# Edge softmax: destinations turned ahead of the scans, and the carries' penalties made by GpSimd

### Which function is being tuned?

```python
def gatv2(x, src, dst, Ws, bs, Wd, bd, attn):
    H, D = attn.shape
    fs = (x @ Ws + bs).reshape(-1, H, D)
    fd = (x @ Wd + bd).reshape(-1, H, D)
    e = jax.nn.leaky_relu(fs[src] + fd[dst], 0.2)
    logits = jnp.einsum('ehd,hd->eh', e, attn)
    m = jax.ops.segment_max(logits, dst, num_segments=N)
    ex = jnp.exp(logits - m[dst])
    denom = jax.ops.segment_sum(ex, dst, num_segments=N)
    alpha = ex / denom[dst]
    out = jax.ops.segment_sum(alpha[:, :, None] * fs[src], dst, num_segments=N)
    return jax.nn.elu(out)
h = gatv2(x, src, dst, W1s, b1s, W1d, b1d, attn1).reshape(N, DIM)
h = layer_norm(h + x, ln1_w, ln1_b)
out = gatv2(h, src, dst, Wos, bos, Wod, bod, attno).reshape(N, DIM)
return layer_norm(out, lno_w, lno_b)
```

### Which lines change?

The transposes of the destinations (`sides` 2 and 3) are issued ahead of those of the maxima (0 and 1) and have semaphores of their own. ScalarE copies the turned destinations out of PSUM, behind the penalties' copies and (in the second run) the fills of `R.sums`. VectorE waits for that copy ahead of its first scans and makes the two comparisons there. GpSimd makes the penalties from them, behind what it already did in this stage; VectorE waits for them ahead of the two short scans. VectorE's own copy out of PSUM has two rows in place of four.

```diff
--- before.py
+++ after.py
@@ -735,6 +735,7 @@
         psR, psC = banks[0:heads, 4:8, :], banks[:, 0, :]
         s_v, s_turn, s_side, s_rows, s_carry, s_back = (c.sem(x) for x in ("v", "turn", "side", "rows", "carry", "back"))
         s_exp, s_exped, s_ret, s_retd = c.sem("exp"), c.sem("exped"), c.sem("ret"), c.sem("retd")
+        s_limit, s_limits, s_read, s_row, s_joins, s_same_ends, s_p = (c.sem(x) for x in ("limit", "limits", "read", "row", "joins", "same_ends", "p"))
         s_same, s_pen, s_empty, s_blank, s_numbers, s_turns = c.sem("same"), c.sem("pen"), c.sem("empty"), c.sem("blank"), c.sem("numbers"), c.sem("turns")
         if summed:
             numbers, turn = c.sb("numbers", [P, TILES]), c.sb("turn", [VQ, 4, TILES])
@@ -759,8 +760,15 @@
                     t = nc.tensor.transpose(banks[0:VQ, n // 4, n % 4 * P:(n % 4 + 1) * P], R.L[:, h, q * VQ:(q + 1) * VQ], R.ident[:])
                     if n % 4 == 3:
                         t.then_inc(s_turn, 1)
+            pe.wait_ge(s_limit, 1)
+            for j in range(2, 4):
+                if j == 2:
+                    pe.wait_ge(s_read, 1)
+                for q in range(4):
+                    last = nc.tensor.transpose(psR[:, j, q * VQ:(q + 1) * VQ], sides[:, q, j, :], R.ident[0:VQ, 0:VQ])
+            last.then_inc(s_limits, 1)
             pe.wait_ge(s_side, 1)
-            for j in range(4):
+            for j in range(2):
                 for q in range(4):
                     last = nc.tensor.transpose(psR[:, j, q * VQ:(q + 1) * VQ], sides[:, q, j, :], R.ident[0:VQ, 0:VQ])
             last.then_inc(s_rows, 1)
@@ -789,6 +797,8 @@
             if summed:
                 for b in range(NB):
                     nc.scalar.activation(R.sums[:, b].rearrange("p (c i) -> p c i", c=NB), bcast(R.ident[:], 1, NB), ACT.Copy, scale=0.0).then_inc(s_empty, 1)
+            act.wait_ge(s_limits, 1)
+            nc.scalar.copy(rowsd[:, 2:4], psR[:, 2:4, 0:NEAR_VISITS]).then_inc(s_row, 1)
             for q in range(4):
                 act.wait_ge(s_exp, q + 1)
                 nc.scalar.activation(S[:, q, :, 1:P + 1], S[:, q, :, 1:P + 1], ACT.Exp, scale=-1.0).then_inc(s_exped, 1)
@@ -808,6 +818,17 @@
                 nc.gpsimd.memset(strip[:], 0.0).then_inc(s_strip, 1)
                 pool.wait_ge(s_strip, 1)
                 nc.gpsimd.tensor_copy(strip[:, ROWS - P:ROWS], R.ident[:]).then_inc(s_strip, 1)
+            chain = Chain(pool, s_p)
+            whole, cont = a[:, 0, :], a[:, 1, :]
+            T1 = NEAR_VISITS - 1
+            pool.wait_ge(s_same_ends, 1)
+            nc.gpsimd.tensor_scalar(a[:, 2, 0:T1], cont[:, 0:T1], -NEG, NEG, ALU.mult, ALU.add)
+            nc.gpsimd.memset(a[:, 3, 0:1], 0.0)
+            nc.gpsimd.tensor_tensor(a[:, 3, 1:NEAR_VISITS], whole[:, 1:NEAR_VISITS], cont[:, 0:T1], ALU.mult)
+            chain(nc.gpsimd.tensor_tensor(a[:, 4, 0:NEAR_VISITS], whole, cont, ALU.mult))
+            chain(nc.gpsimd.tensor_scalar(a[:, 3:5, :], a[:, 3:5, :], -NEG, NEG, ALU.mult, ALU.add))
+            pool.sem_inc(s_joins, 1)
+
         @block.vector
         def _(dve):
             chain = Chain(dve, s_v)
@@ -838,7 +859,9 @@
             chain(nc.vector.memset(S[:, :, :, P + 1:W], NEG))
             for q in range(4):
                 nc.vector.tensor_copy(sides[:, q, 2, :], R.ends[:, 0, q, 1:2].broadcast_to([VQ, heads]))
-                nc.vector.tensor_copy(sides[:, q, 3, :], R.ends[:, 0, q, P:P + 1].broadcast_to([VQ, heads]))
+                last = nc.vector.tensor_copy(sides[:, q, 3, :], R.ends[:, 0, q, P:P + 1].broadcast_to([VQ, heads]))
+            chain(last)
+            dve.sem_inc(s_limit, 1)
             if summed:
                 dve.wait_ge(s_numbers, 1)
                 for q in range(4):
@@ -849,6 +872,14 @@
                 less = bcast(lost[:, n * 4 // heads, :], 1, 4) if heads > 1 else lost[:]
                 last = nc.vector.tensor_tensor(to, banks[0:VQ, n, :].rearrange("p (a b) -> p a b", a=4), less, ALU.add)
             chain(last)
+            dve.sem_inc(s_read, 1)
+            dfirst, dlast = rowsd[:, 2, :], rowsd[:, 3, :]
+            T1 = NEAR_VISITS - 1
+            dve.wait_ge(s_row, 1)
+            nc.vector.tensor_tensor(a[:, 0, :], dfirst, dlast, ALU.is_equal)
+            nc.vector.memset(a[:, 1, T1:NEAR_VISITS], 0.0)
+            chain(nc.vector.tensor_tensor(a[:, 1, 0:T1], dfirst[:, 1:NEAR_VISITS], dlast[:, 0:T1], ALU.is_equal))
+            dve.sem_inc(s_same_ends, 1)
             dve.wait_ge(s_pen, 4)
             it = scans()
             for q in it:
@@ -860,19 +891,9 @@
                 nc.vector.memset(R.counts[:], 0).then_inc(s_blank, 1)
 
             dve.wait_ge(s_rows, 1)
-            chain(nc.vector.tensor_copy(rowsd[:], psR[:, :, 0:NEAR_VISITS]))
-            last, first, dfirst, dlast = (rowsd[:, j, :] for j in range(4))
-            whole, cont, nocont = a[:, 0, :], a[:, 1, :], a[:, 2, :]
-            T1 = NEAR_VISITS - 1
-
-            nc.vector.tensor_tensor(whole, dfirst, dlast, ALU.is_equal)
-            nc.vector.tensor_tensor(cont[:, 0:T1], dfirst[:, 1:NEAR_VISITS], dlast[:, 0:T1], ALU.is_equal)
-            chain(nc.vector.memset(cont[:, T1:NEAR_VISITS], 0.0))
-            chain(nc.vector.tensor_scalar(nocont[:, 0:T1], cont[:, 0:T1], -NEG, NEG, ALU.mult, ALU.add))
-            nc.vector.tensor_tensor(a[:, 3, 1:NEAR_VISITS], whole[:, 1:NEAR_VISITS], cont[:, 0:T1], ALU.mult)
-            nc.vector.tensor_tensor(a[:, 4, 0:NEAR_VISITS], whole, cont, ALU.mult)
-            chain(nc.vector.memset(a[:, 3, 0:1], 0.0))
-            chain(nc.vector.tensor_scalar(a[:, 3:5, :], a[:, 3:5, :], -NEG, NEG, ALU.mult, ALU.add))
+            chain(nc.vector.tensor_copy(rowsd[:, 0:2], psR[:, 0:2, 0:NEAR_VISITS]))
+            last, first = (rowsd[:, j, :] for j in range(2))
+            dve.wait_ge(s_joins, 1)
             nc.vector.tensor_tensor_scan(seen[:, 0, :], a[:, 3, :], last, NEG, ALU.add, ALU.max)
             chain(nc.vector.tensor_tensor_scan(seen[:, 1, ::-1], a[:, 4, ::-1], first[:, ::-1], NEG, ALU.add, ALU.max))
             nc.vector.memset(carry[:, 0, 0:1], NEG)
```

### What does the profiler show before the change?

The page is one execution under the profiler, slowest core; times in us unless marked ns, Lnnn a source line. Parts: engine busy times, 40 slices in busy tenths (PEclk is TensorE's granted clock), DMA queues, the critical chain, the costliest instruction groups (busy, mean ns, idle before and its releaser), DMA issues. The chain is left out here.

```text
span 3972.7 us, 73505 instructions
## 1 busy us (share of the span) xinstructions
PE 3579.0 (90%) x18975; PEld 2486.6 (63%) x18976; DVE 2338.2 (59%) x8246; ACT 1492.3 (38%) x4487; POOL 1332.8 (34%) x1380
## 2 busy tenths in 40 slices
PE   6979999679999798999767689998989988999998
PEld 4657777445555456777566654434557757788886
DVE  5459999978888767999889966501142241111110
ACT  0137777558888422222277724301021001111111
POOL 0146666347777016777466630000000000111110
PEclk9989999879999898999899999999999998999999
DMA  3268888558888328999587730018100029336261
GB/s 119 74 187 293 292 294 291 179 173 293 293 294 292 119 73 288 323 321 323 188 281 215 215 117 0 0 48 318 51 28 0 28 79 355 85 83 223 49 238 43
DMA packets 190279, 711.89 MB, mean 179 GB/s; under 512 B 30133, under 2 KB 52581, under 8 KB 189813
## 3 DMA queue, kind: packets, MB, share of 16 engines
q0 software_dynamic: 108608, 502.39, 39.3%
q1 hardware_dynamic: 81396, 208.22, 14.4%
q10 hardware_dynamic: 192, 0.25, 0.0%
HBM read 777.87 MB, written 33.04 MB: 204 GB/s over the span
## 5 line engine op out<-in xcount | busy, mean ns | idle before, releaser
L700 PE MATMUL l_psZ<-X,ident 128*128 128x396 f32 (+3 forms) x2656 | 807.9, 426 | 0.0
L636 POOL DMA_INDIRECT X<-fs,near_src x664 | 627.8, 946 | 333.7 <-DVE l_psZ L657 301.2
L700 PEld LDWEIGHTS l_psZ<-X,ident 128*128 128x128 f32 x2656 | 497.8, 190 | 185.8 <-issue 2.2
L697 PE MATMUL l_psZ<-fd,l_spread 128*128 x1328 | 450.8, 420 | 48.7 <-ACT l_spread L613 48.7
L984 PE MATMUL a_psO<-a_g,a_sel 128*128 128x396 f32 (+1 forms) x1328 | 458.6, 503 | 12.5 <-DVE a_g L940 11.5
L922 POOL DMA_INDIRECT a_g<-fs,pair_src x332 | 356.1, 1073 | 176.8 <-issue 99.0
L967 ACT ACTIVATE a_g<-a_g,L 128x99 f32<-128x99 f32 x1328 | 373.7, 364 | 95.3 <-DMA a_g<-fs,pair_src 94.3
L984 PEld LDWEIGHTS a_psO<-a_g,a_sel 128*128 128x128 f32 x1328 | 238.0, 190 | 232.7 <-issue 70.6
L2523 PEld LDWEIGHTS r_psH<-r_rowsT,ew_w 128*128 128x128 f32 x2916 | 332.1, 193 | 8.4 <-issue 1.5
L2523 PE MATMUL r_psH<-r_rowsT,ew_w 128*128 128x128 f32 x2916 | 332.4, 276 | 1.1 <-DVE r_rowsT L2481 1.1
L663 DVE SCALAR_TENSOR_TENSOR l_zr<-l_psZ,l_attn 128x99 f32<-128x99 f32 x1660 | 323.8, 255 | 0.0
(11 more groups left out here) (506 smaller groups left out, 5460.3 us busy)
## 6 DMA issues: line engine op xcount, KB each, us to landing
ew_w<-in_L_ffn_w SPq DMA_DIRECT2D x54, 3456.0 KB
l_dsts<-near_rows SPq DMA_DIRECT2D x166, 128.0 KB, 5.4
room<-in_L_ffn_w SPq DMA_DIRECT2D x8, 2304.0 KB
hw_w<-in_L_ffn_w SPq DMA_DIRECT2D x24, 576.0 KB
X<-fs,near_src POOLq DMA_INDIRECT x664, 5.3
H<-in_L_ffn_b SPq DMA_DIRECT2D x27, 384.0 KB
X<-in_x SPq DMA_DIRECT2D x2, 3456.0 KB
a_g<-fs,pair_src POOLq DMA_INDIRECT x332, 4.7
```

Of the source, the lines that this page charges most:

```text
L636: nc.gpsimd.indirect_dma_start(out=g[:, n % RING, :], out_offset=None, in_=fs, in_offset=bass.IndirectOffsetOnAxis(ap=R.near_src[:, n:n + ...
L697: nc.tensor.matmul(psZ[k][:, a, 0:half], spread[:, j // 4, k, :], R.fd[:, ds(b, 1), lo:hi].squeeze(1), start=True, stop=True)
L700: last = nc.tensor.matmul(psZ[k][:, a, 0:hi - lo], R.ident[:], g[:, j, lo:hi], start=False, stop=True, skip_group_check=True)
```

### How long did it take before?

| | before |
|---|---|
| median of 3 runs | 3970.8 us (3970.36 to 3980.03) |
| the profiled execution's own time | 3974.78 us |
| its span in the profile | 3972.7 us |
| TensorE busy | 3579.0 us (90%) |
| VectorE (DVE) busy | 2338.2 us (59%) |
| ScalarE (ACT) busy | 1492.3 us (38%) |
| GpSimd (POOL) busy | 1332.8 us (34%) |

### What did the forecast say?

Each softmax was taken as a serial stage between barriers, set by its VectorE chain: 14 us lost in the second and 1.5 us gained in the first make 12.5 us slower, 3983 us, range 3979 to 3987.

### Did it help?

The kernel needs nearly the same time, 0.38% more.

| | before | after |
|---|---|---|
| median | 3972.25 us (8 runs, 3970.36 to 3980.98) | 3990.14 us (8 runs, 3985.88 to 3992.99) |
| the profiled execution's own time | 3974.78 us | 3992.77 us |
| its span in the profile | 3972.7 us | 3990.8 us |
| first softmax, in the profile | 73.61 us | 74.13 us |
| second softmax, in the profile | 33.69 us | 46.13 us |

The kernel is slower: the ratio of the times is 1.0038, with a 95% interval of 1.0027 to 1.0049, which is 10.7 to 19.5 us. A softmax is measured from its first instruction to the first one of a compute engine in the next stage.

A forecast was written before the change was run, and what follows sets the result against it.

The forecast's parts named there:

- The main cause: Second softmax: VectorE's scans wait for ScalarE's copy behind its fills, 11.1 us later; with GpSimd's penalties behind casts, 14 us lost.
- GpSimd's term: Second softmax: penalties start behind ten casts, at 1986.4, and take about 4 us, so the carry scan starts near 1990.4.
- The first softmax: First softmax: scans wait about 3.2 us, 4.7 us are saved behind them, so 1.5 us net gain.
- way to the other side: Second softmax: if ScalarE's copy were served before its fills end, both layers would gain about 1 us together, 3970 us.
- VectorE's idle microseconds: Second softmax: these may shrink behind the long wait, which would take 1 to 2 us off.
- the last one: Whole kernel: 14 us lost in the second softmax and 1.5 us gained in the first sum to 12.5 us slower, 3983 us.

### Why the prediction had the direction right and the time wrong

The prediction said 3983 us, 3979 to 3987, slower with a chance of 0.54. The kernel took 3990.14, against 3972.25 before.

**The main cause was named rightly.** VectorE, which sets the time of the second softmax, was made to wait for two results whose makers had other work ahead of them in program order. ScalarE's copy of the turned destinations stood behind 11.7 us of fills, so the first scans came 10.9 us later. (11.1 were forecast, though the terms given for it, the end of the fills, 0.7 and 1.0 us, add up to 10.9.) GpSimd's penalties stood behind ten casts, which cost 1.5 us more. The stage grew from 33.69 to 46.13 us. With the copy moved ahead of the fills the stage took 38.70 us and the kernel was only 5.9 us slower than before; with the penalties ahead of the casts too, the stage took 34.75 us and the kernel could not be told from the kernel before (ratio 1.0005, 0.9996 to 1.0015).

**GpSimd's term was too large.** The forecast gave the casts 3.4 us, as in the kernel before, and the penalties 4 us, so 14.2 us lost in the stage; it lost 12.4. The casts took 2.44 us, with VectorE idle beside most of them, and the penalties 3.1 us.

**The first softmax was sized with the wrong sign.** The forecast was 1.5 us gained, from 3.2 lost ahead of the scans and 4.7 saved behind them. The saving was 4.6 and the loss 3.5, but the forecast had GpSimd's penalties hidden beside the scans, and they were not free: a scan of 2.32 us took up to 2.89 beside them, 1.5 us in all, and the stage took 0.5 us longer. With the penalties made by VectorE every scan took 2.32 us again, and the 1.7 us of penalties came back on VectorE: nothing gained either way. With the change in the first softmax alone the kernel was 1.0003 times the kernel before (0.9994 to 1.0012). These two errors of 1.8 and 2.0 us cancelled by luck: the two softmaxes lost 13.0 us, 12.5 were forecast. The same pricing upsets the forecast's way to the other side, a gain of 1 us if ScalarE's copy were served early: with copy and penalties both moved ahead, the two softmaxes were still 1.6 us longer than before.

**VectorE's idle microseconds did not shrink.** The forecast said that those of the second softmax might, behind the long wait; the 1.5 us ahead of the clearing of the counts stood in every profile, with the change and without it (1.51 or 1.52 us).

**The step that failed is the last one: what the two softmaxes lose was taken for the whole difference, laid on one base time, with the rest of the kernel put at no change.** The stages themselves lost 13.0 us in both profiles of the changed kernel, close to the 12.5 forecast. But the base of 3970.8 us was the median of three runs. Eight runs gave 3972.25, single ones lay between 3970.36 and 3980.98, wider than the range of 8 us, and in two later timings the median was 3975.83 and 3975.26, from which the forecast's own 12.5 us would have ended near 3988. And the rest of the kernel moves: its length was 3865.40 and 3869.40 us in two profiles of the kernel before, 3870.53 and 3866.38 in two of the changed one. It went with TensorE's granted clock. Of eight profiles, of both kernels and edited ones, the five with 207 to 216 us at 1.2 GHz outside the softmaxes had a rest of 3864.9 to 3866.4 us, the three with 220 to 228 us one of 3869.4 to 3870.6, and either kernel stood in both groups. The forecast had no term for that. Of the 6.8 us by which 3990.14 lies above the forecast's 3970.8 + 12.5, the base makes 1.5 and the two stages 0.5; the other 4.9 lie outside the two softmaxes.

**What stays open** is a part of the distance. For the four edited kernels the stages and the medians agree to 1 us: 5.5 and 5.9 with the copy moved first, 1.6 and 1.9 with copy and penalties first, 9.8 and 10.8 with the penalties on VectorE, 0.5 and 0.8 with the change in the first softmax alone. For the full change the medians stood 17.9 and 17.0 us apart in two timings and the means 15.1 and 15.7, where the stages show 13.0. The intervals (10.7 to 19.5 and 11.9 to 23 us) hold 13, so scatter is enough to explain the 2 to 5 us that remain. That they are nothing but scatter is not shown.

### What carries over to other kernels?

Work handed to an idle engine is paid for where the engine's program lets it run: look at what stands ahead of it in that engine's order, and at what that in turn waits for, in each place where the function is called, since the second call here had fills and casts that the first had not. And a few microseconds of work that GpSimd does beside VectorE's scans are not hidden, since the scans grow by some of it (1.5 us in the first softmax); once the waits were mended, the change still gained nothing. Before a forecast of 0.3% is made, the base wants more than three runs, and the range at least the width of their scatter.

### What did the runs show of the hardware?

VectorE and GpSimd slowed each other, and they seemed to take turns by whole instructions. In the first softmax of the changed kernel, GpSimd's tensor_scalar of 331 elements started with a scan at 772.27 us and took 2.59 us in place of 0.48, ending 0.3 us behind that scan; a product of 331 elements, 0.87 us with VectorE idle, took 2.74 beside the next scan; and VectorE's copy of 777.06 (0.67 us) and scan of 777.84 (2.89 us) in turn took 0.5 and 0.6 us longer than the same ones undisturbed.

The Trainium skill, page "SBUF — State Buffer", section "SBUF: two separate sides", states that VectorE and GpSimd share one pair of ports as an exclusive lock: of a GpSimd operation and a VectorE operation that is in a two-port mode, or that has two inputs in SBUF while GpSimd's reads SBUF, the one that starts first holds the pair for the whole instruction, and the other blocks fully. The trace agrees in the main: the scans have two inputs in SBUF, and each of GpSimd's slowed operations (2.59, 2.74 and 2.63 us) ended 0.3 to 0.7 us behind a scan's end. One scan fits less well: it began at 774.61, 0.25 us ahead of the end of GpSimd's operation, and took only 0.10 us longer. With the penalties on VectorE, the same scans took 2.32 us.

GpSimd's ten casts showed it too: they took 2.44 us with VectorE idle beside most of them, 3.40 us in the kernel before, where VectorE made the comparisons and penalties beside them, and 4.50 us with the penalties alone put back on VectorE.

TensorE's granted clock was at 1.2 GHz for 32.5 us of the second softmax's 33.7 before and for 44.4 of 46.1 after; TensorE had been busy for 32.1 of the 35.2 us ahead of it, at 2.4 GHz, and was busy for 9.7 and 9.9 us in it.
